# A four-layer kernel with its between-scan stretch reordered, a normalisation moved to GpSimd, and filler matmuls on TensorE

**Profile.** The page is one execution under the profiler, slowest core; times in us unless marked ns, Lnnn a source line. Parts: engine busy times, 40 slices in busy tenths (PEclk is TensorE's granted clock), DMA queues, the critical chain, the costliest instruction groups (busy, mean ns, idle before and its releaser), DMA issues.

```text
span 1773.3 us, 16013 instructions
## 1 busy us (share of the span) xinstructions
PE 1329.7 (75%) x5036; PEld 688.3 (39%) x5036; DVE 1363.4 (77%) x2466; ACT 1010.2 (57%) x1376; POOL 686.7 (39%) x434
## 2 busy tenths in 40 slices
PE   2289678857887878897888788797878788676533
PEld 1233332334225622473235522482236423551133
DVE  2544879897998799878988799869987899419911
ACT  3434746485657557675648566665758564455312
POOL 2001036622672257243662357224743355243311
PEclk9689859976999788995998699987999699877756
DMA  7000000000000100010000100010000000010001
GB/s 198 12 0 1 12 1 1 1 11 24 0 1 11 36 1 24 1 47 1 24 1 12 36 11 14 8 40 1 24 1 28 8 24 1 22 50 12 12 23 36
DMA packets 53333, 34.11 MB, mean 19 GB/s; under 512 B 7145, under 2 KB 50072, under 8 KB 53248
## 3 DMA queue, kind: packets, MB, share of 16 engines
q1 hardware_dynamic: 49152, 25.05, 5.0%
q0 software_dynamic: 4096, 8.05, 1.5%
HBM read 20.32 MB, written 13.11 MB: 19 GB/s over the span
## 4 chain that ended last, share of the span: by engine, by line
PE 31%; issue 25%; DVE 22%; ACT 18%; POOL 2%; DMA 1%; DVEq 0%; SPq 0%; POOLq 0%; ACTq 0%
PE PS L1215 8%; PE PS L1236 6%; DVE bst L837 3%; DVE hidden L993 3%; DVE wide L927 3%; PE PS L1413 2%; PE PS L1245 2%; PE PS L1199 2%; PE PS L1405 2%; PE PS L1373 2%; PE PS L1223 2%; ACT wide L726 2%; ACT wide L727 2%; ACT wide L736 2%; ACT wide L734 1%
## 5 line engine op out<-in xcount | busy, mean ns | idle before, releaser
L927 DVE TENSOR_TENSOR_SCAN wide<-wide,PS 128x1024 f32<-128x1024 f32 x256 | 583.9, 2281 | 12.0 <-ACT wide L645 9.6
L527 POOL TENSOR_TENSOR XS<-XS,wide 128x1024 f32<-128x1024 f32 x226 | 451.4, 1998 | 358.1 <-DVE clear_of L944 354.8
L1215 PE MATMUL PS<-XT,w1b_s 128*128 128x512 f32 x512 | 325.8, 723 | 0.0
L645 ACT ACTIVATE wide<-DT,nega 128x1024 f32<-128x1024 f32 x256 | 290.0, 1139 | 28.8 <-DVE wide L927 27.7
L674 ACT ACTIVATE hidden<-PS,b_s 128x512 f32<-128x512 f32 x256 | 174.7, 683 | 205.4 <-DVE hidden L993 133.7
L1236 PE MATMUL PS<-hidden,w2b_s 128*128 128x512 f32 x512 | 274.2, 623 | 3.9 <-DVE hidden L993 3.9
L993 DVE TENSOR_TENSOR hidden<-hidden,PS 128x512 f32<-128x512 f32 x256 | 168.7, 665 | 51.7 <-PE PS L1223 49.3
L1236 PEld LDWEIGHTS PS<-hidden,w2b_s 128*128 128x128 f32 x512 | 98.9, 199 | 135.7 <-issue 115.0
L1245 PE MATMUL PS<-bs3T,sel_bs 48*128 48x512 bf16 x512 | 112.4, 442 | 49.7 <-DVE wide L927 38.9
L1223 PE MATMUL PS<-g3T,sel_gate 24*128 24x512 bf16 x128 | 52.4, 409 | 87.6 <-DVE hidden L993 80.8
L1215 PEld LDWEIGHTS PS<-XT,w1b_s 128*128 128x128 f32 x512 | 87.1, 209 | 76.5 <-issue 68.7
(11 more groups left out here) (190 smaller groups left out, 2194.3 us busy)
## 6 DMA issues: line engine op xcount, KB each, us to landing
X<-_attn_hidden_states_dram SPq DMA_DIRECT2D x8, 512.0 KB, 4.1
XD<-slot_x SPq DMA_DIRECT2D x8, 512.0 KB, 5.0
slot_y<-Y SPq DMA_DIRECT2D x8, 512.0 KB, 3.2
out_dram<-Y SPq DMA_DIRECT2D x7, 512.0 KB, 3.5
w1d_s<-in_L_ffn_W_dram SPq DMA_DIRECT2D x1, 2048.0 KB
w2d_s<-in_L_ffn_W_dram SPq DMA_DIRECT2D x8, 256.0 KB
w1b_s<-in_L_ffn_W_dram SPq DMA_DIRECT2D x1, 1024.0 KB
w2b_s<-in_L_ffn_W_dram SPq DMA_DIRECT2D x8, 128.0 KB
```

What stands on the lines that cost most here:

```text
L527: g.tensor_tensor(out=YX[:, d, :], in0=YX[:, d, :], in1=HS[:, k % N_H, :], op=ALU.add)\
L645: s.activation(dA[:, k % N_A, :], DT[:, d, :], ACT.Exp, scale=nega[:, d, n_:n_ + 1])\
L927: v.tensor_tensor_scan(HS[:, k % N_H, :], dA[:, k % N_A, :], flat(PS[:, bank:bank + 2, :]), 0.0, ALU.mult, ALU.add)\
L1215: m.matmul(PS[:, Z0 + j % 2, :], w1b_s[:, e, f * P:(f + 1) * P], XT1[:, h * CH:(h + 1) * CH], start=True, stop=True).then_inc(sems["z_ps_d ...
```

**Timings so far.**

| Quantity | Before |
|---|---|
| measured time, median of 3 (lowest to highest) | 1770.59 us (1768.85 to 1770.69) |
| profiled execution | 1775.79 us, span 1773.3 us |
| PE busy | 1329.7 us (75%) |
| DVE busy | 1363.4 us (77%) |
| ACT busy | 1010.2 us (57%) |
| POOL busy | 686.7 us (39%) |
| mean granted TensorE clock | 0.843 of full speed |

**Reference program.**

```python
# A: attention-like
Q = l2_normalize(layernorm(x) * ln_weight + ln_bias); K = l2_normalize(k_weight)
s = clip(Q @ K.T, -1 + 1e-6, 1 - 1e-6)                    # 1024 x 512 per batch row
x1 = layernorm(x + l2_normalize((1 - arccos(s) / pi) ** 9 @ q_weight) + bias)
# B: 8 experts, dense, top-2 gates
x2 = layernorm(x1 + sum_e gate[:, e] * (relu(x1 @ W1[e] + b1[e]) @ W2[e] + b2[e]))
# C: state space, 256 channels x 16 states, scan over 1024 tokens
xs, z = split(x2 @ W_in); xs = silu(causal_conv4(xs)); dt = softplus(xs @ W_dt + b_dt); Bs = xs @ W_x
h_t = h_{t-1} * exp(-A * dt_t) + Bs_t;  y = (sum_states(h) + D * xs) * silu(z)
x3 = layernorm(x2 + y @ W_out)
# D: top-1 switch routing, capacity 128 tokens per expert
slot = rank of the token within its expert (cumsum of the one-hot mask); dropped if slot >= 128
out = layernorm(x3 + gate * (gelu(x3 @ W1[e]) @ W2[e]))
```

**Change tried.** The parts of the gap get a new order. Layer A's transposes for the next row move into step 30 of `mix_and_scan`, and the first two of its four score blocks behind that step loop; the scores read a buffer and banks that are free then. The norm x3 = layernorm(...) of C, done on ACT with eight instructions, becomes two whole-row instructions on GpSimd in the turns up to row 5. D's transposes, logits, routing, slots and scatter for these rows move behind D's experts, and the scatter behind C's delta. D's expert inputs are transposed and copied early; the copies of z go between the gelus. One DVE instruction of D's gate (`over` to `w2`) moves up into the slot computation. TensorE gets filler matmuls (`keep_clock`) whose results nobody reads: 42 of 512 columns in bf16 in a full turn.

```diff
                 if has_a:
-                    part("a_turn", a)
+                    part("a_score", a, 0)
+                    part("a_score", a, 1)
+                if has_b:
+                    part("b_turn_back", b)
+                    part("b_out", b, 0)
+                if has_a:
+                    part("a_logs", a, 0)
+                    part("a_score", a, 2)
+                if has_b:
+                    part("b_out", b, 1)
+                if has_a:
+                    part("a_score", a, 3)
+                    part("a_logs", a, 1)
                 if has_c:
                     part("c_out", i)
...
+                if has_d and not inline:
+                    part("x3_apart", i)
+                    part("d_turn", i)
                 if has_a:
                     part("a_angle", a)
                 if has_c1:
-                    part("c_conv", c1)
...
+                    part("c_conv", c1, beside)
+                if beside:
+                    part("d_ffn", late, a, i, c1)
...
                 if has_a:
                     part("a_mix", a, 0)
+                if has_d and not inline:
+                    part("d_pos", i)
+                if has_a:
                     part("a_mix", a, 1)
...
+                if has_d and not inline:
+                    part("d_route", i)
+                    part("d_slots", i)
...
                     part("c_delta", c1, 1)
+                if has_d and not inline:
+                    part("d_scatter", i)
...
+                elif what == "x3_apart":
+                    pool.wait_ge(sems["rstdC_done"], raised("rstdC_done", b, 1))
+                    g.tensor_tensor(out=x3(b)[:, :, :], in0=Y2[:, :, :],
+                                    in1=S2["mv"][:, :, 0:1].to_broadcast([P, NT, H]), op=ALU.subtract)\
+                        .then_inc(sems["x3_centred"], 1)
+                    pool.wait_ge(sems["x3_centred"], raised("x3_centred", b, 1))
+                    g.tensor_tensor(out=x3(b)[:, :, :], in0=x3(b)[:, :, :],
+                                    in1=S2["rstd"][:, :].unsqueeze(2).to_broadcast([P, NT, H]), op=ALU.mult)\
+                        .then_inc(sems["x3_done"], 1)
...
-                elif what == "c_norm" and c == 2:
-                    norm_out(S2, x3(b), Y2, "C", b, None, "x3_done")
...
                     for e in range(E):
-                        if c is not None and 1 <= e <= 3:
-                            square(c, e - 1)
+                        if c is not None:
+                            if e == 1:
+                                copy_z(d, 0)
+                                copy_z(d, 1)
+                            elif 2 <= e <= 4:
+                                square(c, e - 2)
+                            elif e == 5:
+                                copy_turned(xt3(a), 2, a, "x3T_ps_done", "x3T_done")
+                            elif e == 6:
+                                copy_z(d, 2)
+                                copy_z(d, 3)
...
+                    v.tensor_scalar(S["w2"][:, :], S["pos"][:, :], float(CAP), None, ALU.is_lt)
...
-                    step(v.tensor_scalar(S["w2"][:, :], S["over"][:, :], -1.0, 1.0, ALU.mult, ALU.add), m, b)
...
+            def keep_clock(bank, times):
+
+                for _ in range(times):
+                    m.matmul(PS[:, bank, :], onesb[:, :], identb[:, :].unsqueeze(1).to_broadcast([P, TPC, P]),
+                             start=True, stop=True)
+
...
+                    if spare is not None and t < NT - 1:
+                        keep_clock(spare, 1)
...
+                        if a is not None and j == NJ - 2:
+                            if c is not None:
+                                pe.wait_ge(sems["scan_done"], raised("scan_done", c, NK - 1))
+                            turn(a, XL, 4, "qT_ps_done", "qn_done", 1)
+                    if a is not None:
+                        score(a, 0)
                     if b is not None:
                         down(b, NJ - 2)
+                    if a is not None:
+                        if c is not None:
+                            pe.wait_ge(sems["scan_done"], raised("scan_done", c, NK))
+                        score(a, 1)
+                    if b is not None:
                         down(b, NJ - 1)
                 elif what == "scan_ahead":
                     if c.start == 0:
+                        keep_clock(3, 4)
...
-                    logits(b, XT1, wr_s, 2, "x1T_done", "lgB_ps_done")
+                    logits(b, XT1, wr_s, 2, "x1T_done", "lgB_ps_done", 3)
...
                     up(b, 0)
+                    keep_clock(3, 12)
                     pe.wait_ge(sems["g3_done"], raised("g3_done", b, 1))
...
+                    keep_clock(0, 6)
                     pe.wait_ge(sems["vrel_done"], raised("vrel_done", b, 2))
                     for t in range(NT):
+                        if t:
+                            keep_clock(0, 1)
...
                 elif what == "c_delta":
+                    keep_clock(3, 6)
                     need_apart(pe, "bs3_done", b, 1)
```

More of the change, by code:

```diff
@@ L126, in x3, with xt3 @@
             return X3[:, b % 2]
+        def xt3(b):
+            return hidden[:, 0:2, :].rearrange("p a t -> p (a t)") if b > LAST_LATE else XT2
         def got(b):
@@ L314, in turn @@
                 late = i - 1 if 1 <= i <= LAST_LATE + 1 else None
-                inline = i if i > LAST_LATE else None
+                beside = late is not None and has_a
+                inline = has_d and i > LAST_LATE
                 if has_a:
@@ L327, in turn @@
                 if has_b:
-                    part("b_turn_back", b)
+                    part("b_out", b, 2)
                 if has_c:
                     part("c_norm", i, 0)
-                if has_b:
-                    part("b_out", b, 0)
-                if has_c:
-                    part("c_norm", i, 1)
[L335 to L338, removed]
-                if has_a:
[L340 to L347, removed]
+                if late is not None:
+                    part("d_slots_turn", late)
+                    if not beside:
+                        part("d_slots_turned", late)
+                if inline:
+                    part("c_norm", i, 1)
+                    part("c_root", i)
+                    part("x3_now", i)
+                    part("d_turn", i)
+                elif has_d:
+                    part("c_norm", i, 1)
+                if has_a:
+                    part("a_dlog", a, 0)
                 if has_c1:
                     part("c_turn", c1)
-                if has_d:
+                if beside:
+                    part("d_slots_turned", late)
+                if has_d and not inline:
+                    part("c_root", i)
+                if inline:
+                    part("d_turned", i)
+                    part("d_logits", i)
                     part("d_route", i)
                 if has_a:
-                    part("a_logs", a, 1)
-                if has_d:
+                    part("a_dlog", a, 1)
+                if inline:
+                    part("d_pos", i)
                     part("d_slots", i)
+                    part("d_scatter", i)
                 if has_c1:
                     part("c_in", c1)
+                if has_d and not inline:
+                    part("x3_apart", i)
+                    part("d_turn", i)
                 if has_a:
@@ L360, in turn @@
                 if has_c1:
[L361 to L365 removed]
+                    part("c_conv", c1, beside)
+                if beside:
+                    part("d_ffn", late, a, i, c1)
+                elif late is not None:
+                    part("d_ffn", late)
                 elif has_a:
@@ L369, in turn @@
                     part("a_square", a, 2)
+                if late is not None and not beside:
+                    part("d_get", late)
                 if has_c1:
                     part("c_silu", c1)
+                if has_d and not inline and not beside:
+                    part("d_turned", i)
+                    part("d_logits", i)
                 if has_a:
                     part("a_mix", a, 0)
+                if has_d and not inline:
+                    part("d_pos", i)
+                if has_a:
                     part("a_mix", a, 1)
[L375 to L379, removed]
+                if has_d and not inline:
+                    part("d_route", i)
+                    part("d_slots", i)
+                if beside:
+                    part("d_get", late)
+                if inline:
+                    part("d_load", i)
+                    part("d_slots_turn", i)
+                    part("d_slots_turned", i)
+                    part("d_ffn", i)
+                    part("d_get", i)
                 part("log_exp_table", None)
@@ L616, in norm_out @@
                 act.wait_ge(sems[f"nmr{block_name}_done"], raised(f"nmr{block_name}_done", b, 1))
```

(96 more changed lines are left out.)

42 lines of the change are left out of this document (23 added, 19 removed).

**Estimate beforehand.** DVE was taken to bound the steps, a chain from TensorE to ACT and back the gap. 3 + 2 + 7 = 12 us a turn, over six turns 72 us, gave 1700 us, range 1662 to 1742.

**Outcome.** New time over old: 0.9831, so faster.

The kernel takes 1740.23 us (median of 4 runs, 1739.01 to 1741.87) where the kernel before takes 1770.60; the ratio is 0.9831, with a 95% interval of 0.9814 to 0.9848. That is 30 us faster, where 71 us were forecast: the direction is right, and less than half of the gain came. The profiled execution of the new kernel has a span of 1738.1 us, that of before 1773.3. The profiled execution of before lay 5.2 us above its median (1775.79), so the two traces differ by 35.2 us and the medians by 30.4.

A forecast was written before the change was run, and what follows sets the result against it.

The forecast's parts named there:

- The step that failed: Gap's end and first steps: fillers hold the clock; C's delta and B's logits give some 4 us, first steps at most 3.
- The last gap: Turns that fill and drain the pipeline, outside the six full turns: they were to add only little.
- The small instruction: End of the gap: moving one small instruction that took 2.13 us was to give 2 us a turn.
- The front and middle: Gap's front and middle: earlier scores, norm off ACT and earlier gelu table were to give 3 us a turn.
- The first logarithm: Front of the gap, on ACT: expected near 730 us instead of 739.64, with two score blocks computed at the steps' end.
- The arctangents: Gap, after the logarithms: to end only some 2 to 3 us sooner, as the second pair of logarithms waits for DVE.
- the gelu table: Middle of the gap: early copies of D's inputs and z copies between gelus bring its load some 6 us forward.
- D's experts, bound by TensorE: Gap, after the gelu table: they become TensorE-bound, logits inside them, and lose about 3 of the 6 us again.
- The count of turns: Whole kernel: six full turns at 12 us each were to make 72 us.
- The way to the other side: Clock falls anyway, 42 fillers queue ahead of real work, GpSimd's norm delays D's transposes: 5 us a turn; slower, 0.09.

**Why the direction was right and the size was not.**

**The main cause.** The faster time comes from the new order of the gap alone. With it and no filler at all the kernel took 1729.96 us, 42 us under the 1772.40 us of the kernel before beside it; with the fillers it takes 1740.23. The fillers, in the number chosen and in this order, cost some 10 us on balance; put into the old order alone they brought 8 us (1764.72 us). The prediction had it the other way round: of its 72 us, 18 were to come from the order, 12 from moving one small instruction and 42 from the clock.

**The step that failed** was "If the fillers hold the higher level, the matmuls of C's delta and B's logits give some 4 us and the first steps at most 3", 7 us in each of six turns. In the gap the fillers gave 1.5 us a turn on average (five gaps of 423.7 us in sum without them, 416.0 with them): C's projection Bs = xs @ W_x takes 4.77 us bare at a falling clock and 4.64 us at the full clock with fillers between its parts. In the steps they did not hold the higher level, and gave less than nothing: the step stretches, from the first scan of a row to the end of its last, sum to 797.1 us without them and 805.2 us with them.

**Why the steps gave nothing.** The forecast read DVE's 8.36 busy us of 10 in one turn as usual. Busy time of that turn's step stretch and of the two behind it, in the kernel before (columns: stretch, length, busy us of PE, PEld, DVE, ACT and POOL, granted clock, DMA share, GB/s):

```profile
811.47:917.60 106.13, 88.59 (x211) 27.87 (x210) 102.62 (x151) 65.76 (x96) 64.79 (x32) 0.85 0.04 10
1009.06:1112.47 103.41, 84.12 (x211) 27.06 (x210) 102.53 (x151) 65.76 (x96) 64.80 (x32) 0.90 0.04 11
1204.50:1307.48 102.98, 83.69 (x211) 27.07 (x210) 102.33 (x151) 65.66 (x96) 64.78 (x32) 0.90 0.04 11
```

The turn that was read is a long one, with 3.5 us of idle DVE (102.62 busy of 106.13 us); the next two have 0.9 and 0.7, so that there was next to nothing to gain.

What lengthens a stretch is that the clock comes back late. With 12 fillers ahead of the transposes of B's gates TensorE still sat idle for 3.3 to 3.9 us there, and the clock fell to 0.50 just as the steps began, in all seven stretches in which B's experts run. In four it stayed down for 6.8 us, which cost about 1 us at most; in three for 17.1 us, until 24 us behind the first scan, which cost about 3 us each. In the new order without fillers the clock had fallen long before, was back 13 us behind the first scan in the full turns, and the stretch took 103.06 us with DVE busy for 102.49.

The number of fillers alone does not decide how late the clock comes back, and what does stays open: it was late in two of the seven in the kernel before, which has no fillers, in none of the new order without them, and in none of the old order with the same 12. What the runs do show is that a wait filled whole ends the matter: with 26 fillers the clock did not fall there in any of the seven, the stretches sum to 794.6 us, and the kernel took 1730.85 us. The Trainium skill, page "TensorE: Matmul & The Clock Gate", Part 1, says that the slow clock is the default and that activity releases it. These rows agree on the two levels, 1.00 and 0.50, but in three turns TensorE was busy for some 16 us before the clock rose.

**The last gap** was put down as "little" and cost 6.3 us. Ahead of the last row the fillers put C's projection back by about 2 us, and so DVE's split of it met GpSimd's adds, whereupon a cast of 0.30 us took 5.33. With these fillers alone left out that gap went from 101.9 to 96.3 us (95.7 before) and the kernel to 1733.31.

**The small instruction** of D's gate was to give 2 us a turn by being moved out of the way, and gave none. It had taken 2.13 us because GpSimd's 2.35 us add ran beside it, not by itself: at its place the next instruction, `gk`, a product of two 128x8 tensors that took 0.17 us in the kernel before, now takes 2.12 beside the same add.

**The front and middle** were right in kind and too small in size: 3 us were forecast, and layer A's sums come 7.2 us sooner. The first logarithm came 8.7 us behind the last scan, which is 729 us on the old scale (near 730 was said). The arctangents ended 5.8 us sooner, not 2 to 3, and the gelu table came 9.5 sooner instead of 6; D's experts, bound by TensorE, gave back 2.4 of these (3 were said). Of the two parts that were tried apart, C's norm on GpSimd is the large one: with it on ACT again, right ahead of the tanh, the kernel took 1760.95 us and each gap was 4.2 us longer. The two score blocks inside the steps show 0.9 us a gap, which is not clear of noise (1745.64 us with them behind the steps). The rest, the z copies between the gelus and the late routing, was not separated.

**The count of turns** was six, and five gaps have the full content. The first, which has no experts of D in it, gained 2.0 us.

**The way to the other side**, the clock falling all the same and the fillers standing in the queue, did happen in part: between them they took the 10 us. GpSimd's norm did not delay D's transposes: in the turn at 707 us it was done at 736.75 us, and TensorE came to them at 739.18. It did slow DVE beside it, where two differences of logarithms took 6.17 us instead of 4.58, but next to nothing was lost by it: ACT had work until 734.97 us and took up the second at 735.02.

**What to carry to other kernels.**

Compare the same stretch in several turns before putting a price on it: the one turn that was read had 3.5 us of idle DVE, its neighbours under 1. A filler pays only where TensorE truly waits, and it should cover that wait whole; one that stopped 3.5 us short let the clock fall just as dense work began, and one placed where nothing waits delayed real work. An instruction of 128x8 elements that takes 2 us is likely held up by something beside it, as it was here, and moving it hands the wait to the next.

**What the hardware showed that was not expected.**

- With TensorE at work without a break, the granted clock took between about 4 and 16 us to return from 0.50 to 1.00 at the same place of the program, from turn to turn and from kernel to kernel. In the 35 falls at the start of the steps, in the five traces with 12 fillers at B's gates, it stayed at 0.50 for 6.8, 10.2 or 17.1 us, and for no other time. What picks one of the three is not shown.
- A mean clock says little of the time: 0.861 without fillers goes with 1729.96 us, 0.889 with 12 at B's gates with 1740.23, and 0.917 with 26 with 1730.85.
- GpSimd's elementwise adds stop small DVE instructions: a cast of 128x128 from 0.30 to 5.33 us beside two adds that took 4.64 us, a product of 128x8 from 0.17 to 2.12 us beside one of 2.35. The Trainium skill, "GPSIMD Engine Reference", section 1, lists the SBUF interface as shared with VectorE, with contention for instructions in a 2-port mode or with two SBUF inputs. The product, with two inputs, agrees; for the cast, which has one, the page would ask for the 2-port mode, which no row here shows.
